# A one-hot compare for table look-ups on VectorE: one two-tensor compare over four chunks in place of four scalar compares

## What was changed

The four `tensor_scalar` compares of a half, each 512 ids against one row number per partition, become one `tensor_tensor` compare over 4 x 512 elements. Its first operand is the ids, repeated over the four chunks, its second the four row numbers, each repeated over the 512 samples. The output, its type and the semaphores are the same.

```diff
-                for c in range(HALF_CHUNKS):
-                    k = HALF_CHUNKS * half + c
-                    ins = dve.tensor_scalar(onehot[half][:, c, :], ids_wide[:, n % SET, :],
-                                            row_number[:, k:k + 1], None, ALU.is_equal)
-                ins.then_inc(onehot_built, 1)
+                shape = [P, HALF_CHUNKS, WIDE]
+                dve.tensor_tensor(onehot[half][:], ids_wide[:, n % SET, :].unsqueeze(1).to_broadcast(shape),
+                                  row_number[:, HALF_CHUNKS * half:HALF_CHUNKS * (half + 1)].unsqueeze(2)
+                                  .to_broadcast(shape), ALU.is_equal).then_inc(onehot_built, 1)
```

## The computation

```python
e = jnp.stack([tbl_0[ids[:, 0]], ..., tbl_25[ids[:, 25]]], axis=1)   # ids (2048, 26), rows of 128 f32
all_emb = concatenate([r_bottom_output[:, None, :], e], axis=1)      # (2048, 27, 128)
gram = jnp.einsum('bfd,bgd->bfg', all_emb, all_emb)
z = gram[:, triu_i, triu_j]                                          # 351 pair products
h = concatenate([z, r_bottom_output], axis=1)
h = jnp.maximum(h @ W_top1 + b_top1, 0.0)                            # 479 -> 512
h = jnp.maximum(h @ W_top2 + b_top2, 0.0)                            # 512 -> 256
y = h @ W_top3                                                       # 256 -> 1
```

## Where the time went without the edit

| | before |
|---|---|
| time, median of 3 runs (us) | 431.9 (430.84 to 431.96) |
| span of the profiled execution (us) | 701.2 |
| granted TensorE clock, mean | 0.732 |
| PE busy (us) | 383.4 |
| DVE busy (us) | 168.3 |
| ACT busy (us) | 153.0 |
| POOL busy (us) | 286.0 |

### One profiled run, no edit

One profiled execution on the slowest core, in us unless ns is written; L12 is line 12 of the kernel. 1 busy time (PEld: TensorE's weight loads), 2 busy tenths in 40 slices (PEclk: granted clock), 3 DMA queues, 4 the chain that ended last, 5 costly groups with the idle time before them and its releaser, 6 DMA issues.

```text
span 701.2 us, 12532 instructions
## 1 busy us (share of the span) xinstructions
PE 383.4 (55%) x5364; PEld 294.9 (42%) x5364; DVE 168.3 (24%) x375; ACT 153.0 (22%) x264; POOL 286.0 (41%) x299
## 2 busy tenths in 40 slices
PE   1550931691845829268193663728638194562587
PEld 0440720571724617146171542616426173441476
DVE  3440910160311502125030330304304050010220
ACT  1240210440302403032030421205012041210343
POOL 6545677027063360723607144170442706335001
PEclk9885875695775958569586785857859587595599
DMA  5456232032011310103102041020310211111100
GB/s 144 131 124 173 70 98 53 11 95 53 12 42 28 102 49 8 51 21 100 49 9 53 22 107 39 18 54 23 99 38 21 52 25 44 28 31 45 26 12 13
DMA packets 29295, 38.06 MB, mean 54 GB/s; under 512 B 8954, under 2 KB 19169, under 8 KB 29244
## 3 DMA queue, kind: packets, MB, share of 16 engines
q0 software_dynamic: 9312, 18.94, 10.6%
q1 hardware_dynamic: 16944, 16.78, 8.9%
q10 hardware_dynamic: 2988, 1.56, 0.8%
HBM read 34.16 MB, written 0.01 MB: 49 GB/s over the span
## 4 chain that ended last, share of the span: by engine, by line
PE 52%; issue 41%; DMA 4%; ACT 2%; SPq 0%; DVE 0%; ACTq 0%; DVEq 0%
PE looked_ps L358 18%; PE gram_ps L384 15%; PE mlp_ps L416 9%; PE turned L370 5%; PE mlp_ps L428 4%; DMA gram<-tbl 3%; ACT embT L560 1%; PE mlp_ps L436 1%; ACT gram L215 1%; SPq L233 0%; DMA z<-gram 0%; ACT staged L553 0%; DVE onehot L479 0%; ACT parts L566 0%; ACT embT L225 0%
## 5 line engine op out<-in xcount | busy, mean ns | idle before, releaser
L335 POOL DMA_INDIRECT rows<-tbl,ids_now x288 | 282.1, 980 | 359.4 <-DVE ids_now L470 252.0
L384 PE MATMUL gram_ps<-embT 128*27 128x27 f32 x4096 | 108.7, 206 | 260.4 <-issue 252.1
L384 PEld LDWEIGHTS gram_ps<-embT 128*27 128x27 f32 x4096 | 75.8, 117 | 299.3 <-issue 298.6
L358 PE MATMUL looked_ps<-onehot,parts 125*128 125x512 f32 x512 | 143.3, 431 | 50.9 <-issue 27.2
L479 DVE TENSOR_SCALAR onehot<-ids_wide,row_number 128x512 fp32r<-128x512 int32 x256 | 106.9, 483 | 149.7 <-PE looked_ps L358 122.2
L215 ACT COPY gram<-gram_ps 27x432 f32<-27x432 f32 x124 | 63.4, 511 | 357.8 <-PE gram_ps L384 331.1
L358 PEld LDWEIGHTS looked_ps<-onehot,parts 125*128 125x128 f32 x512 | 101.3, 207 | 75.7 <-issue 54.1
L225 DVE COPY embT<-turned 128x512 f32<-128x512 f32 (+2 forms) x84 | 49.6, 592 | 339.7 <-PE turned L370 339.5
L416 PE MATMUL mlp_ps<-z,w 126*128 126x256 f32 (+1 forms) x216 | 56.0, 401 | 1.9 <-DMA z<-gram 1.9
L370 PE MATMUL turned<-identity,rows 128*128 128x128 f32 x288 | 53.0, 301 | 2.5 <-issue 2.0
L416 PEld LDWEIGHTS mlp_ps<-z,w 126*128 126x128 f32 x216 | 41.7, 218 | 7.4 <-DMA z<-gram 2.2
(11 more groups left out here) (18 smaller groups left out, 41.0 us busy)
## 6 DMA issues: line engine op xcount, KB each, us to landing
ids_wide<-ids_looked SPq DMA_DIRECT2D x32, 256.0 KB
rows<-tbl,ids_now POOLq DMA_INDIRECT x288
gram<-tbl SPq DMA_DIRECT2D x6, 500.0 KB
bottom<-bottomT SPq DMA_DIRECT2D x8, 128.0 KB
gram<-tbl ACTq DMA_DIRECT2D x2, 500.0 KB
z<-gram SPq DMA_DIRECT2D x7, 78.0 KB
w<-W ACTq DMA_DIRECT2D x1, 512.0 KB
z<-gram SPq DMA_DIRECT2D x7, 69.0 KB
```

Source lines behind the costliest of these rows:

```text
L335: pool.indirect_dma_start(rows[p][:, GATHERED.index(f), :], None, tables[f - 1], bass.IndirectOffsetOnAxis(ap=ids_now[p][:, f - 1:f], axis=0),
L358: mm = pe.matmul(looked_ps[n % 2][:], parts[0:VROWS, n, part, HALF_CHUNKS * half + c, :], onehot[half][0:VROWS, c, :], start=(half == 0 an ...
L384: mm = pe.matmul(gram_ps[h][QUAD * c:QUAD * c + F, q, :], e, e, start=True, stop=True)
```

## On the chip

Change in run time: +14.9%.

The kernel takes 497.64 us (median of 4 runs, 495.86 to 498.49) against 431.92 us before: ratio 1.149, 95% interval 1.143 to 1.154, 65.7 us more.

A forecast was written before the change was run, and what follows sets the result against it. The prediction took the row of gathers on GpSimd to bound the kernel. To 431.9 us before it added 60 us, two thirds of 90 us of held gathers: about 492 us, 8 in 10 between 455 and 520.

The forecast's parts named there:

- The bound: Whole kernel: 288 gathers of 0.98 us with 0.30 us between them, 369 us in one row, most likely bound it.
- VectorE's price: Compares on VectorE: 2.1 to 2.4 us replaces about 1.65 us, 31 us over the loop's 48 halves, mostly hidden.
- The hold of one compare: Gathers beginning inside a compare: held some 1.7 us a half against about 0.3 us before, 1.4 us more.
- The share of halves that count: Holds over all 64 halves would give 90 us; two thirds counted, 60 us, as some fall where GpSimd waits.
- The rival of not slower: Gathers' beginnings rarely fall in a compare, scalar sets' 0.3 us goes away: 422 us; chances faster 0.05, within 0.3% 0.03.
- The rival of VectorE alone: If gathers are not the bound, only VectorE's 31 us in the loop count: 463 us; no separate chance given.

## Afterwards

### Why the prediction was right, and which terms were off

Main cause: the kernel is bound by its 288 gathers on GpSimd, and a gather that begins while VectorE runs the two-tensor compare is held until that instruction ends: 59 of the 60 that began inside one ended 0.81 to 0.85 us after it. The plain scalar compares hold gathers as well, but each lasts only about 0.4 us, and the one large compare 2.29 us. The gathers' busy time rose from 291.4 to 358.3 us, 66.9 us, beside a loss of 65.7 us. With the same two-tensor compare in four pieces the kernel took 440.1 us. With four scalar compares that also write a sum, a form that keeps VectorE busy with compares longest of all (174.6 us, against 145.5 us with the change) but held no gather, it took 433.6 us. The kernel took 497.6 us with the change, and the one before 433.2 us beside these runs. What in an instruction's form decides whether it holds a gather was not isolated.

Point by point:

- **The bound.** The prediction put 288 gathers of 0.98 us with 0.30 us between them in one row, and took TensorE's 252 us of waiting in the first trace, which spans 701 us, for a cost of profiling. A second trace of the same kernel spans 430.6 us, with gathers of 1.01 us, dense from the third tile on; the wait of 252 us ahead of the gram matmuls is 16.4 us there. This step held.
- **VectorE's price.** Forecast 2.1 to 2.4 us a compare, 0.65 us more a half and mostly hidden. Measured 2.29 us. With the same compare cut in four, which takes 2.49 us a half, the kernel took 6.9 us more than before in all. This step held.
- **The hold of one compare.** Forecast 1.7 us a half against 0.3 us before, so 1.4 us more. This term was too large. Counted over the gathers' usual 0.947 us, the changed kernel lost 288 x (1.244 - 0.947) = 85.5 us, 1.34 us a half; before it was 288 x (1.012 - 0.944) = 19.6 us, 0.31 us a half. (Eight two-tensor subtracts outside the look-ups are in both.) The difference is 1.03 us a half. Three things made the hold shorter than 2.3 - 0.6 = 1.7 us. A freed gather ended 0.82 us after the compare, and not its whole 0.95 us after it. The held gathers began 0.73 us into the compare in the mean, and not 0.6. And only 59 of the 64 compares held one, by 1.43 us each.
- **The share of halves that count.** Forecast two thirds of 64, for those that fall where GpSimd waits anyway. This term was too small: the 1.03 us are a mean over all 64 halves, and 64 x 1.03 = 66 us arrived in full, as GpSimd pauses for long only twice, near the start. By luck the two errors nearly cancelled: 60 us forecast, 65.7 us measured. The point of 492 us is 5.6 us low for that reason, and was not got right term by term.
- **The rival of not slower** said that a compare rarely meets a gather's beginning. It does: gathers begin every 1.25 us and the compare lasts 2.29 us, so in a dense row a compare nearly always meets one (59 of 64 did). The part of it that was true, that the scalar compares' own cost of some 0.3 us a half goes away, is in the difference above.
- **The rival of VectorE alone** said that, if the gathers are no bound, only VectorE's 31 us count: 463 us. The kernel took 497.6 us, and with the compare in four pieces, which costs VectorE more, 440.1 us.

The Trainium skill, "SBUF — State Buffer", section "Who interferes with whom", says that a VectorE instruction with two inputs in SBUF contends with a GpSimd instruction that reads SBUF, not with one that only writes it. The traces agree: a gather already under way when the compare began kept its 0.94 us, and one that began inside it was held. Whether a gather reads SBUF there, for its ids, is not shown; the trace shows only that the beginning is what waits. The same section of the Trainium skill leaves the scalar form that also writes a sum out of those that take the shared ports, and the trace agrees: none of the 114 gathers that began inside one was held.

### What to carry to other kernels

Where GpSimd issues a dense row of gathers, VectorE's instructions are priced first by what they do to the gathers, and only then by their own time: here the compares with the most VectorE work, 174.6 us, cost nothing measurable, and those with 29 us less of it cost the kernel 64 us more. Look for gathers whose length is above their median and see what VectorE ran when they began. Keep two-tensor instructions short beside gathers (2.49 us in four pieces cost 57 us less than 2.29 us in one), or use a scalar form. Once the holds are gone the gain ends: with compares that hold nothing the kernel was no faster than before, as the chain of waits then ran through TensorE and VectorE and no longer through the gathers.

### What the runs showed of the hardware that was not expected

- The sum-writing scalar compare ran at 0.67 us from one to the next for 512 elements, against about 0.4 us for the plain one (eight in 3.25 us), and held no gather; the plain one is faster and costs a gather that begins inside it 0.2 to 0.3 us.
- Where the compare was split, eight short two-tensor compares near the start of the kernel took 5.02 us, 0.63 us each, and the gathers beside them stayed at 0.94 to 0.95 us. Gathers begin every 1.25 us, twice the compares' distance, so they all began at about the same place between two compares. Over the whole trace 65 of the 105 gathers that began inside a short compare were not held, nearly all of them at its very start or end. How much of a hold is seen can thus hang on two periods that happen to match, and part of the 57 us that the split saved may be owed to that.
- One gather of that kernel took 5.33 us, held through several short compares and a subtract in a row; why is open.
- One trace of the unchanged kernel spanned 701.2 us and the next 430.6 us. Which instructions overlapped and how long each took could be used from the first; its idle times ahead of the gram matmuls could not.
